# A four-layer block (attention, recurrent cell, attention, experts) on 8 cores: first products taken operand by operand, first context split on two engines, and some work of rounds 0, 1, 2 and 5 in other places

### What is the reference?

```python
# x: 8 sequences x 100 x 256; ctx: 8 x 361 x 192
x = x + tanh(g_xattn[0]) * L0_xattn(layernorm(x), ctx)   # 8 heads of 64, softmax(q k^T / 8) v, then Wo, bo
x = x + tanh(g_ffn[0])   * L0_ffn(layernorm(x))          # scan over the 8 sequences:
#   f = sigmoid(xt wf + c uf + bf); i = sigmoid(xt wi + c ui + bi); g = tanh(xt wc + c uc + bc); c = f*c + i*g
#   h = tanh(x wo + c_final uo + bo)
x = x + tanh(g_xattn[1]) * L1_xattn(ctx, layernorm(x))   # 4 heads, keys from context and latents, masked
x = x + tanh(g_ffn[1])   * L1_ffn(x)                     # 32 experts, top 4, and a shared one of 4 blocks
```

### What does the change do?

- The first context's high part is written in two pieces (ScalarE), one for each chunk of rows. VectorE subtracts the first (`ct_first`), GpSimd the second (`ct_split`); all later `whi` numbers rise by one.
- `first_k` and `first_q` issue the products of k(0,0) and q0(0,0) in the order in which their operands come, each behind its own wait.
- The memset of P is cut in two, and the fill products start after the first half; 4 of them instead of 5.
- `FIRST0` has k(0,1) ahead of q0(0,1).
- The tanh of the gains and what VectorE makes of it leave pair 0: the tanh is at pair 2, the bias and the cell at pair 4, the rest at pair 8. At pair 4 the remainder of the first output (`out_low(0)`) stands ahead of the jobs.
- In round 1 k(2,0) comes ahead of "wo" 0, q(2,0) moves from before the scores of pair 6 to pair 5, and v(2,2) from round 2 to pair 6. In round 5 the jobs "ct" 1 and 2 are each done later: "ct" 1 at pair 22 ahead of the scores' place, "ct" 2 at pair 22 behind it.

The new semaphore's name in the lists is left out here.

```diff
@@ -278,24 +278,24 @@
             elif b == 1:
-                first = [[("k", 1, 3)], [("xt", 2), ("v", 2, 0), ("wo", 0)], [("q", 2, 0)], [("v", 2, 1)]]
-                second = [[], [("k", 2, 0), ("k", 2, 1)], [("xc", 0)], [("gfi", 0), ("ot", 1)]]
+                first = [[("k", 1, 3)], [("xt", 2), ("v", 2, 0), ("k", 2, 0), ("wo", 0)], [("v", 2, 2)], [("v", 2, 1)]]
+                second = [[], [("k", 2, 1), ("q", 2, 0)], [("xc", 0)], [("gfi", 0), ("ot", 1)]]
             elif b == NB - 1:
...
                 even = b % 2 == 0
-                first = [[], [("q", b, 1) if even else ("xt", n), ("v", b, 2), ("wo", b - 1)], [("k", n, 0), ("k", n, 1)], [("v", n, 1)]]
+                first = [[], [("q", b, 1) if even else ("xt", n)] + [("v", b, 2)] * (b > 2) + [("wo", b - 1)], [("k", n, 0), ("k", n, 1)], [("v", n, 1)]]
                 second = [[("k", b, 2), ("k", b, 3)], [("gc", b - 2), ("v", n, 0)], [("xc", b - 1)] if even else [("q", n, 0), ("xc", b - 1)],
...
                     second[0].append(("ct", 0))
-                    first[1].insert(0, ("ct", 1))
-                    first[2].append(("ct", 2))
+                    first[2].append(("ct", 1))
+                    second[2].append(("ct", 2))
             return (second if place else first)[c]
...
         BEFORE0 = [("xt", 0), ("k", 0, 0), ("q0", 0, 0)]
-        FIRST0 = [("q0", 0, 1), ("k", 0, 1)]
+        FIRST0 = [("k", 0, 1), ("q0", 0, 1)]
         AFTER0 = [("gc", NB - 2), ("wo", NB - 1), ("kv", 2)] + [(n, NB - 1) for n in ("cl", "x1", "gfi", "gc", "xo")]
@@ -325,6 +325,8 @@
                     sp.wait_ge(ct_split, b - 1)
+                if b == 2:
+                    sp.wait_ge(ct_first, 1)
                 sp.dma_start(cT[:, s, :, :], chunks(ctx_t[b], KD)).then_inc(ld_ct[s], 16)
@@ -469,10 +471,12 @@
             power0(1)
-
-            pool.wait_ge(whi, 6)
+            pool.wait_ge(whi, 2)
+            pool.tensor_tensor(cTs[1][:, 0, 1, :], cT[:, 0, 1, :], cTs[0][:, 0, 1, :].bitcast(F), ALU.subtract).then_inc(ct_split, 1)
+
+            pool.wait_ge(whi, 7)
             pool.tensor_tensor(W0H[CR:128, 1, 1, :], chunks(raw_v, KD)[CR:128, 1, :], W0H[CR:128, 1, 1, :].bitcast(F), ALU.subtract).then_inc(wv_split, 1)
-            pool.wait_ge(whi, 8)
+            pool.wait_ge(whi, 9)
             pool.wait_ge(q_split, 2)
@@ -637,6 +641,30 @@
                     m = pe.matmul(dst, xc[1][:, j, :], Wg[0][:, j, lo:lo + n], start=False, stop=not start and j == pieces[-1])
+                return m
+
+            def first_k(dst, cols, cH, cL):
+
+                pe.wait_ge(whi, 3)
+                pe.matmul(dst, W0H[:, 0, 0, cols], cH[:, 0, :], start=True, stop=False)
+                pe.wait_ge(ct_first, 1)
+                pe.matmul(dst, W0H[:, 0, 0, cols], cL[:, 0, :], start=False, stop=False)
+                pe.wait_ge(k_split, 1)
+                pe.matmul(dst, Wkv0L[:, 0, cols], cH[:, 0, :], start=False, stop=False)
+                pe.matmul(dst, W0H[:, 0, 1, cols], cH[:, 1, :], start=False, stop=False)
+                pe.wait_ge(ct_split, 1)
+                return pe.matmul(dst, W0H[:, 0, 1, cols], cL[:, 1, :], start=False, stop=True)
+
+            def first_q(dst, cols):
+
+                pe.wait_ge(whi, 4)
+                emptied(("xt", 0))
+                for k in range(KD):
+                    for v in range(2):
+                        pe.matmul(dst, Wq0[0][:, k, cols], xnT0[v][:, k, :], start=k == v == 0, stop=False)
+                pe.wait_ge(q_split, 1)
+                for k in range(KD):
+                    m = pe.matmul(dst, Wq0[1][:, k, cols], xnT0[0][:, k, :], start=False, stop=k == KD - 1)
                 return m
@@ -666,12 +694,16 @@
                     c = key[2]
+                    cols = slice(c * 128, (c + 1) * 128)
+                    cH, cL = (t[:, b % 2, :, :] for t in cTs)
+                    if b == c == 0:
+                        m = first_k(dst[:, 0:LE], cols, cH, cL)
+                        m.then_inc(j1, 1)
+                        return
                     if c == 0:
...
                         pe.wait_ge(k_split, min(c + 1, 3))
-                    cols = slice(c * 128, (c + 1) * 128)
-                    cH, cL = (t[:, b % 2, :, :] for t in cTs)
                     product(dst[:, 0:LE], [W0H[:, 0, 0, cols], Wkv0L[:, 0, cols]], [cH[:, 0, :], cL[:, 0, :]], True, False)
@@ -689,8 +721,10 @@
                     c = key[2]
+                    if c == 0:
+                        first_q(dst[:, 0:2 * S], slice(0, 128)).then_inc(j1, 1)
+                        return
                     pe.wait_ge(q_split, 1 + c)
-                    emptied(("xt", 0))
                     for k in range(KD):
@@ -743,7 +777,7 @@
             pe.wait_ge(zeroed, 1)
-            keep_busy(5)
+            keep_busy(4)
             for key in BEFORE0:
@@ -1047,7 +1081,8 @@
             act.wait_ge(ld_ct[0], 16)
-            high(cTs[0][:, 0, :, :], cT[:, 0, :, :])
+            for k in range(2):
+                high(cTs[0][:, 0, k, :], cT[:, 0, k, :])
             high_tile(0, raw_k, 0, ld_wk)
@@ -1081,8 +1116,6 @@
-            act.wait_ge(ld_small, 16 * 4)
-            act.activation(gains[:, :], rowb[:, 0:4], ACT.Tanh).then_inc(tanh_g, 1)
             for p in range(HEADS0 // 2):
@@ -1100,6 +1133,9 @@
                 later = around0(p, 1)
+                if p == 2:
+                    act.wait_ge(ld_small, 16 * 4)
+                    act.activation(gains[:, :], rowb[:, 0:4], ACT.Tanh).then_inc(tanh_g, 1)
                 if c % 2 and p + 1 < HEADS0 // 2:
@@ -1226,7 +1262,8 @@
-            dve.memset(P[:, :, :], 0.0).then_inc(zeroed, 1)
+            dve.memset(P[:, 0:2, :], 0.0).then_inc(zeroed, 1)
+            dve.memset(P[:, 2:QUAD, :], 0.0)
             def low_k(src, lo, n):
@@ -1370,26 +1407,34 @@
                 standardise(XN0[:, b, :], X[:, b, :], 0, b).then_inc(xn0, 1)
-            low_part(cTs[1][:, 0, :, :], cT[:, 0, :, :], cTs[0][:, 0, :, :], 1, ct_split)
-            low_k(tile_of(raw_k, 0), 0, 2)
+            low_part(cTs[1][:, 0, 0, :], cT[:, 0, 0, :], cTs[0][:, 0, 0, :], 1, ct_first)
+            low_k(tile_of(raw_k, 0), 0, 3)
             beside(BEFORE0[0])
-            low_tile_q(0, 3)
+            low_tile_q(0, 4)
             for key in BEFORE0[1:]:
                 beside(key)
-            low_k(tile_of(raw_k, 1), 128, 4)
-            low_tile_q(1, 5)
+            low_k(tile_of(raw_k, 1), 128, 5)
+            low_tile_q(1, 6)
             for g in range(2):
                 maximum(g)
-            low_part(Wkv0L[:, 1, :], chunks(raw_v, KD)[:, 0, :], W0H[:, 1, 0, :], 6, wv0_split)
+            low_part(Wkv0L[:, 1, :], chunks(raw_v, KD)[:, 0, :], W0H[:, 1, 0, :], 7, wv0_split)
             for key in FIRST0:
                 beside(key)
-            low_k(half_of(raw_k, 1), 256, 7)
+            low_k(half_of(raw_k, 1), 256, 8)
             for p in range(HEADS0 // 2):
...
                     normalise(b - 1)
+                if p == 4:
+                    dve.wait_ge(tanh_g, 1)
+                    own_result(dve.tensor_scalar(bob[:, 0, :], bob[:, 0, :], gains[0:S, 0:1], None, ALU.mult))
+                    dve.tensor_scalar(cell2[:, :], cell2[:, :], 2.0, None, ALU.mult).then_inc(celld, 1)
+                    out_low(0)
+                if p == 8:
+                    dve.tensor_scalar(qk_gain[:, :], colv[:, QN_G:QN_G + 1], colv[:, KN_G:KN_G + 1], DH ** -0.5, ALU.mult, ALU.mult)
+                    dve.tensor_scalar(bob[:, 1, :], bob[:, 1, :], gains[0:S, 1:2], None, ALU.mult)
                 for key in around0(p, 0):
@@ -1397,7 +1442,7 @@
                     beside(key)
-                if c == 0 and b:
+                if c == 0 and b > 1:
                     out_low(b - 1)
@@ -1418,13 +1463,6 @@
                     low_ct(b + 2)
-                if p == 0:
-
-                    dve.wait_ge(tanh_g, 1)
-                    dve.tensor_scalar(qk_gain[:, :], colv[:, QN_G:QN_G + 1], colv[:, KN_G:KN_G + 1], DH ** -0.5, ALU.mult, ALU.mult)
-                    dve.tensor_scalar(cell2[:, :], cell2[:, :], 2.0, None, ALU.mult).then_inc(celld, 1)
-                    dve.tensor_scalar(bob[:, 1, :], bob[:, 1, :], gains[0:S, 1:2], None, ALU.mult)
-                    own_result(dve.tensor_scalar(bob[:, 0, :], bob[:, 0, :], gains[0:S, 0:1], None, ALU.mult))
                 if c == 1 and b:
...
                 if c == 1 and b >= 2:

```

More of the change, by code:

```diff
@@ L247, in build @@
                  "plink",
-                 "tanh_g", "whi", "zeroed", "ident_set", "wg_raw", "wg_high", "wg_split", "wo_raw", "k_split", "q_split", "wv0_split", "wv_split", "wo_split", "ct_high", "ct_split",
+                 "tanh_g", "whi", "zeroed", "ident_set", "wg_raw", "wg_high", "wg_split", "wo_raw", "k_split", "q_split", "wv0_split", "wv_split", "wo_split", "ct_high", "ct_first", "ct_split",
                  "st0", "rs0", "xn0", "st1", "rs1", "xn1",
@@ L259, in build @@
```

(2 more changed lines are left out.)

### Where does the old version spend its time?

How to read it: one execution, slowest core, us unless ns; L and a number is a source line. 1 busy time by engine, 2 the same in 40 slices (tenths; PEclk the granted TensorE clock), 3 DMA queues, 4 the chain that set the end, 5 groups by cost and what they waited for, 6 DMA issues and landing times.

```text
span 269.4 us, 5156 instructions; the slowest of 8 cores (267.6 to 269.4 us)
## 1 busy us (share of the span) xinstructions
PE 255.3 (95%) x1902; PEld 204.2 (76%) x1902; DVE 191.1 (71%) x447; ACT 142.5 (53%) x351; POOL 64.7 (24%) x77
## 2 busy tenths in 40 slices
PE   5999998899999999999999999999888999999995
PEld 2467886689978988888797988887766657777774
DVE  2797888657986974995886596484886757867640
ACT  1376764943755574276275656454454516574620
POOL 1144573710700510430080051060462100000000
PEclk9999999999999999999999999999999999999999
DMA  5999983010001001000000000009530194573100
GB/s 69 296 242 350 287 305 142 0 57 2 0 2 55 2 2 55 4 0 2 0 2 1 1 2 2 0 7 334 214 148 2 36 330 182 162 306 88 71 0 15
DMA packets 6480, 25.46 MB, mean 95 GB/s; under 512 B 1096, under 2 KB 2008, under 8 KB 5176
## 3 DMA queue, kind: packets, MB, share of 16 engines
q1 hardware_dynamic: 6456, 25.14, 29.2%
HBM read 25.04 MB, written 0.10 MB: 93 GB/s over the span
## 4 chain that ended last, share of the span: by engine, by line
PE 77%; DVE 6%; ACT 6%; DMA 4%; SPq 3%; issue 3%; POOL 0%; DVEq 0%; ACTq 0%
PE bank L554 13%; PE bank L556 11%; PE bank L555 11%; PE bank L577 7%; PE bank L598 6%; PE bank L933 6%; PE bank L565 4%; DMA cell<-in_rows 4%; PE bank L604 2%; PE bank L689 2%; PE bank L688 2%; PE bank L676 1%; PE bank L677 1%; PE bank L924 1%; ACT P L998 1%
## 5 line engine op out<-in xcount | busy, mean ns | idle before, releaser
L998 ACT ACTIVATE P<-bank,nmax 100x361 f32<-100x361 f32 x64 | 35.3, 565 | 32.4 <-DVE nmax L1258 32.2
L410 POOL TENSOR_TENSOR RS<-MV,nhalf 100x1 f32<-100x1 f32 x18 | 10.0, 558 | 118.4 <-DVE MV L1212 70.6
L1258 DVE TENSOR_REDUCE nmax<-bank 100x1 f32<-100x361 f32 x64 | 29.7, 525 | 3.1 <-PE bank L598 3.1
L1264 DVE COPY PT<-bank 128x300 f32<-128x300 f32 x32 | 14.8, 462 | 18.1 <-PE bank L565 18.0
L1365 DVE TENSOR_TENSOR wL<-w_raw,wH 128x1024 fp32r<-128x1024 f32 x18 | 22.0, 1250 | 7.7 <-ACT wH L974 7.7
L565 PE MATMUL bank<-ident,P 100*128 100x100 f32 x192 | 22.3, 250 | 0.6 <-ACT P L998 0.4
L565 PEld LDWEIGHTS bank<-ident,P 100*128 100x128 f32 x192 | 19.1, 140 | 2.7 <-ACT P L998 1.2
L1223 DVE TENSOR_TENSOR kT0L<-bank,kT0H 128x362 fp32r<-128x362 f32 x32 | 16.2, 530 | 4.9 <-ACT kT0H L974 4.7
L974 ACT ACTIVATE wH<-w_raw 128x1024 fp32r<-128x1024 f32 x18 | 18.5, 1059 | 0.0
L554 PE MATMUL bank<-WgH,xcH 128*100 128x256 f32 (+1 forms) x52 | 18.4, 353 | 0.0
L577 PE MATMUL bank<-PT,v 128*64 128x100 f32 (+1 forms) x384 | 18.4, 251 | 0.0
(11 more groups left out here) (272 smaller groups left out, 702.1 us busy)
## 6 DMA issues: line engine op xcount, KB each, us to landing
w_raw<-in_wmoe SPq DMA_DIRECT2D x5, 1536.0 KB, 8.8
w_raw<-in_wmoe SPq DMA_DIRECT2D x4, 1024.0 KB, 9.3
cT<-in_ctx_t SPq DMA_DIRECT2D x8, 362.0 KB, 8.5
w_raw<-in_wmoe SPq DMA_DIRECT2D x4, 512.0 KB, 3.8
Wg_raw<-in_wgate SPq DMA_DIRECT2D x1, 1536.0 KB, 14.5
w_raw<-in_w SPq DMA_DIRECT2D x4, 256.0 KB, 8.2
Wlat<-in_wlat SPq DMA_DIRECT2D x1, 768.0 KB, 12.1
X<-in_x SPq DMA_DIRECT2D x1, 672.0 KB, 14.3
```

Source lines behind the costliest of these rows:

```text
L998: act.activation(P[:, g % QUAD, 0:L], SBANK[g % QUAD][0:S, 0:L], ACT.Exp, bias=nmax[:, g:g + 1], accum_out=esum[:, g:g + 1]).then_inc(expd, 1)
L1258: dve.tensor_reduce(nmax[:, g:g + 1], SBANK[g % QUAD][0:S, 0:L], AX.X, ALU.max, negate=True).then_inc(maxed, 1)
```

### How fast was the old version?

| | |
|---|---|
| time, median of 3 | 270.79 us (270.76 to 270.89) |
| the profiled execution's own time | 271.31 us |
| its span, slowest core (core 0) | 269.4 us |
| the other cores' spans | 267.6 to 268.6 us |
| mean granted TensorE clock, all cores | 0.999 to 1.000 |
| TensorE busy | 255.3 us (95%) |
| VectorE busy | 191.1 us (71%) |
| ScalarE busy | 142.5 us (53%) |
| GpSimd busy | 64.7 us (24%) |

### What was predicted before the run?

The prediction took TensorE to bound the kernel (95% of the span), with gains only from its idle time and late starts. It summed 0.9 + 1.2 + 1.1 - 0.7 = 2.5 us gained: 268.3 us, range 266.9 to 270.1.

### Did it help?

Run time went up by 1.2%.

The changed kernel took 273.19 us (median; 272.63 to 275.45) where the kernel before took 270.77 us (270.56 to 270.89) on the same chip: a ratio of 1.0115, 95% interval 1.0094 to 1.0136. It is slower. Medians are of all executions; ratios and counts of cores leave out those in a slow state, in which the cores of one die as a group fell behind the other's (one of six here). The profiled execution took 274.81 us, with a span of 272.9 us on its slowest core, core 6.

What follows compares the result with a forecast made beforehand.

Steps and rivals of the forecast that it cites:

- the place of k(2,0): Second round: k(2,0) ahead of the first output projection, with the output's remainder earlier, was to gain 1.1 us.
- The fill product left out and the shorter memset: Start: said to keep TensorE from being in the way of the first transposes; no separate time in the sum.
- a way to a slower kernel: Start: TensorE not at full pace, first products slower until 18 us, some 4 us added, 272.3 us; chance of slower 0.07.
- The wait of ScalarE for the cell row: First round: the 1.90 us wait before copying P's transposes goes with the gains moved to pair 2; 1.2 us gained.
- The first products by operand: Start: split rounding and remainders, and products issued on what is there, bring the first scores about 0.9 us earlier.
- The other moves: Rounds 2 and 5: these moves act where TensorE hardly idles, so nothing was counted.
- The 0.7 us taken back for GpSimd's split of Wo: Second round: split starts at 29.59 us when its DMA lands; DVE, earlier at the standardising, waits, costing 0.7 us.

### Why was the prediction wrong, and where its parts were right?

Forecast was 268.3 us (266.9 to 270.1), faster than 270.79; measured was 273.19 us (ratio of the executions compared 1.0115), so slower by 2.4 us and outside the range. Two steps failed: what the fewer and earlier fill products do, which had no term in the sum, and the place of k(2,0), which was counted as a gain.

**Main cause: TensorE's clock fell to half on most cores, after idle stretches that the change made or lengthened.** In five executions of the changed kernel the clock was 0.994 or less on 31 of 40 cores, and the slowest core was among these every time; before the change it was 0.998 or more on all cores. In the changed kernel, cores that kept it took 265.6 to 268.2 us (median 266.2), those that lost it had a median of 270.1 us and went up to 273.7. With four fill products in place of five and the shorter memset alone, on the kernel before, the time was 273.68 us (ratio 1.0100). With that part put back in the changed kernel, and k(2,0) (a projection of the context) put back behind round 0's output projection, it was 269.24 us (0.9948), with the clock held on all cores.

**The fill product left out and the shorter memset were said to keep TensorE out of the way of the first transposes, and their cost was put at nothing; this step failed: alone they cost 2.9 us (273.68 against 270.83 us).** They did what was said where the data was in: in the kernel with this part alone the transposes began at 7.27, 7.60 and 8.45 us on the three cores without a gap (9.38 to 10.57 us on all eight before), and the cores that kept the clock had a median of 266.35 us, against 268.3 us before. But the fills start 1.07 us earlier (1.98 instead of 3.05 us) and one is missing, so in the changed kernel they end at about 8 us, while the transposes wait for x's DMA and statistics until 9 to 10 us on most cores. The gap was 1.1 to 2.3 us on six of the eight, and on three of these (3, 5 and 6) the clock fell at about 10 us.

The prediction named a way to a slower kernel here: with one fill product fewer TensorE isn't brought to full pace, which it priced at some 4 us and 272.3 us in all, and it gave slower 0.07. The size was about right: in the kernel with the fill part alone, cores that fell took 270.05 us in the median and those that didn't 266.35, so 3.7 us each. The mechanism was right only in part. TensorE did reach full pace: on core 6 the four transposes took 0.54 us at 9.10 us, and the clock fell after that, behind the gap. And one fill fewer is not enough by itself: with four fills started late (and k(2,0) put back) the clock fell on 1 of 32 cores. The chance was far too low. The trace before showed the reason to give it more: on core 5 the transposes already waited 0.64 us for their data behind five late fills.

```profile
10.16 0.53 PE L652 MATMUL bank<-ident,XN 100*128 100x100 f32 x4 [0.64 <-DVE XN L1219]
```

Starting 1.07 us earlier and dropping one of the fills makes such a wait longer, or makes one, on every core whose x isn't in when they end.

**The job k(2,0), a projection of the context for round 2, moved ahead of round 0's output projection, with the remainder of the output first, was counted as 1.1 us gained; it lost about 2.3 us.** The jobs take banks in turn, three of them here: k(2,0), as fourth, gets that of k(1,3), which VectorE must first empty, and the projection then gets that of the transposes. TensorE waited 1.3 us for the one and 1.1 us for the other, where it had waited 1.2 us in all. The reorder on VectorE didn't help either, since k(1,3)'s remainder now follows the bias and cell work. The product of bias and gain took 1.07 us, not the 0.34 us that it took in its old place; GpSimd's subtractions (5.26 us) ran beside it and ended 0.16 us before it did, though whether they are the reason was not tested. Even with k(2,0) put back, the projection waited 1.34 us, now for k(1,3)'s bank. With only the fill part put back the kernel took 271.51 us, with k(2,0) put back too 269.24. Of the 2.3 us, about 1.4 show on cores that kept the clock too (median 268.2 against 266.8 us); the rest goes with the clock, which fell on 14 of 80 cores.

**The wait of ScalarE for the cell row (1.90 us), counted as 1.2 us gained, gave nothing on most cores.** It was real, but TensorE had jobs to do meanwhile. Core 3 of the kernel before, its timeline:

```profile
17.70 0.41 PE L598 MATMUL bank<-kT0H,qT0H 64*100 64x362 f32 x2
...
18.64 0.20 ACT L1085 ACTIVATE gains<-consts 128x4 f32<-128x4 f32 x1 [1.06 <-DMA cell<-in_rows]
...
20.46 0.80 PE L565 MATMUL bank<-ident,P 100*128 100x100 f32 x6
```

And core 0 of the kernel with both parts put back, which has no such wait:

```profile
17.69 0.41 PE L602 MATMUL bank<-kT0H,qT0H 64*100 64x362 f32 x2
...
19.03 0.57 ACT L1032 ACTIVATE P<-bank,nmax 100x361 f32<-100x361 f32 x1 [0.63 <-DVE nmax L1294]
...
20.45 0.68 PE L569 MATMUL bank<-ident,P 100*128 100x100 f32 x6
```

From the scores of pair 1 to the next transposes of P both take 2.76 us: TensorE does the products of v(0,1) and k(0,2) between them without a pause. Only core 0, where the row landed latest, had lost time: 7.80 us from the first scores to these transposes (14.36 to 22.16), against about 7.2 us on the others. The prediction read the term from that core, and even there its row gives TensorE only 0.43 us of waiting for ScalarE ahead of these transposes.

**The first products by operand, counted as 0.9 us, gave at most 0.3.** From the first transposes to the first scores it was 3.79 us on core 0 before; with both parts put back it was 3.52 to 3.85 us, 3.53 on core 0. This is read from traces; the edit was not run alone.

**The other moves were given nothing; that of q(2,0), the queries of round 2, gave about 0.7 us.** Before, it was issued in pair 6, and the first scores of round 2, in pair 7, waited for its remainder. With it in pair 5 the wait is gone, as the timelines of these scores show, of core 0 of the kernel before and of core 0 with both parts put back:

```profile
53.01 0.41 PE L598 MATMUL bank<-kT0H,qT0H 64*100 64x362 f32 x2 [0.71 <-DVE qT0L L1301]
```

```profile
51.18 0.41 PE L602 MATMUL bank<-kT0H,qT0H 64*100 64x362 f32 x2
```

**The 0.7 us taken back for GpSimd's split of Wo did not appear.** It was expected to start when its DMA lands, and VectorE to wait behind it. With both parts put back it started at 26.70 us on core 0, where it had been 29.59 us; VectorE waited for nothing of GpSimd's from 20 to 40 us, and TensorE was busy for all of the 18 us from 21 to 39 us:

```profile
26.70 1.89 POOL L487 TENSOR_TENSOR Wo0H<-w_raw,unit 128x1024 fp32r<-128x1024 f32 x1 [4.42 <-DMA w_raw<-in_wo]
```

```profile
21.00:39.00 18.00, 18.00 (x164) 15.64 (x163) 14.30 (x33) 11.60 (x32) 10.82 (x7) 1.00 0.95 314
```

In all, the good parts are worth 1.6 us (270.83 to 269.24 us), not 2.5, and the two that slow the clock cost 4 us. The 0.3 and 0.7 us above make up about 1.0 of the 1.6; where the rest comes from is not shown.

### What carries over to other kernels?

Fill products are there to last until the data is in, on the core where it comes latest: before taking one out or starting them sooner, look on all cores at the idle time that follows them, and give a fall of the clock a real chance when it grows. A job moved ahead of another also moves through the ring of banks, so ask whose bank it will get and which engine must still empty it. A wait of a helping engine counts only if TensorE is idle at its end; read it on several cores, since the slowest core's wait may be its own.

### What did the runs show that was not expected?

Nothing in these traces tells in advance on which core the clock falls: it looks like chance. Gaps of 1.14 us (core 6) and 2.29 us (core 5) in the changed kernel brought it down, while core 7 kept it after a wait of 2.1 us in the same execution. A wait ahead of the transposes isn't the only kind that counts: in the kernel with four fills started late, the one core that fell had none there, but waits of 1.01 and 0.59 us just behind. The clock stayed at half for about 3 to 10 us at a time. So one part of a change can shorten the best cores (263.9 us with k(2,0) put back alone, where the cores of the kernel before have a median of 268.3) and still lengthen the time, which is that of the slowest of eight.

At the start, fill pieces ran at about 0.85 us each, and a pair took 1.02 us later, though the granted clock reads 1.00 in both stretches: in the first microseconds the pace of the pieces tells more than that column. The loads of the fill pieces on core 0 before the change:

```profile
8.29 0.29 PEld L743 LDWEIGHTS bank<-P 100*100 100x100 f32 x1 [0.56 <-issue]
9.14 0.29 PEld L743 LDWEIGHTS bank<-P 100*100 100x100 f32 x1 [0.56 <-issue]
9.72 0.17 PEld L743 LDWEIGHTS bank<-P 100*100 100x100 f32 x1 [0.28 <-issue]
```

They are 0.85 us apart until 9.14 us and then 0.58.
